# Batch 0's softmax denominators in two column halves, its values and residual ahead of batch 1's shifts, and x's bias in smaller pieces

## The diff under test

Batch 0's denominators go to two banks, 256 tokens to each, and their transpose follows in two halves. Batch 0's values come ahead of batch 1's first shift, `add_x(0)` ahead of the denominators and `add_x(1)` behind `combine(0)`. x's bias is added in three pieces at other places of GpSimd's order, and the two powers of batch 0's second normalisation follow each other. ScalarE's weight casts (`high_half`) are put in other places, `renormalise(1)` comes ahead of `base_variances(0)`, and three warm-up matmuls (two at the front, one behind batch 0's first transposes) are taken out.

```diff
--- before.py
+++ after.py
@@ -48,7 +48,7 @@
 E = 16
 I = 128
 K = 4
-WARM = (9, 3)
+WARM = (9, 1)
 TOP = 8
 SCALE = 1.0 / float(HD) ** 0.5
 EPS = 1e-5
@@ -195,9 +195,10 @@
         QUERY_STEPS = ((0, slice(0, N // 2), bank[0], bank[1]), (0, slice(N // 2, N), bank[4], bank[5]),
                        (1, slice(0, N // 2), bank[0], bank[6]), (1, slice(N // 2, N), bank[1], bank[7]))
         SC = [bank[2:6], [bank[6], bank[7], bank[0], bank[1]]]
-        DEN = [bank[2], bank[6]]
-        OV = [bank[3], bank[1]]
-        WO = [[bank[4], bank[2]], [bank[1], bank[1]]]
+        FIRST_DEN = [bank[2], bank[5]]
+        DEN = bank[6]
+        OV = [bank[4], bank[1]]
+        WO = [[bank[3], bank[2]], [bank[1], bank[1]]]
         XNT = [[bank[5], bank[3]], [bank[6], bank[6]]]
         LGP = [bank[4], bank[1]]
         GTP = [bank[7], bank[6]]
@@ -334,13 +335,14 @@
                                         par("token_mask").unsqueeze(1).to_broadcast([P, NB, SQ]),
                                         ALU.mult).then_inc(mxd_pool, 1)
 
-            def add_bias(b):
-                if b:
+            def add_bias(i):
+                b, lo, hi = NORM_STEPS[i]
+                if b == 0:
+                    pool.wait_ge(xl_made, hi)
+                else:
                     pool.wait_ge(xl1_made, T)
-                else:
-                    pool.wait_ge(xl_made, T)
-                nc.gpsimd.tensor_tensor(x_sb[:, b], x_sb[:, b],
-                                        row_sb[:, 0:D].unsqueeze(1).to_broadcast([P, T, D]),
+                nc.gpsimd.tensor_tensor(x_sb[:, b, lo:hi], x_sb[:, b, lo:hi],
+                                        row_sb[:, 0:D].unsqueeze(1).to_broadcast([P, hi - lo, D]),
                                         ALU.add).then_inc(xb_made, 1)
 
             def split(e):
@@ -376,14 +378,16 @@
             pool.wait_ge(pk_in, 16)
             nc.gpsimd.tensor_scalar(LESS[:], par("group_mask").unsqueeze(2).to_broadcast([P, HG, KV]), -1.0,
                                     None, ALU.mult).then_inc(less_made, 1)
+            pool.wait_ge(rows_in, 32)
+            add_bias(0)
             power(2)
+            pool.wait_ge(xl1_made, T)
+            add_bias(1)
             spread_maximum(0)
             spread_maximum(1)
             spread_maximum(2)
             spread_maximum(4)
             spread_maximum(5)
-            pool.wait_ge(rows_in, 32)
-            add_bias(0)
             spread_maximum(6)
             spread_maximum(7)
             pool.wait_ge(pk2_in, 16)
@@ -392,13 +396,13 @@
             nc.gpsimd.tensor_tensor(wgs[:, E:2 * E], par("wg"), wgs[:, 0:E].bitcast(FP32),
                                     ALU.subtract).then_inc(wgl_made, 1)
             power_12(0)
+            power_12(1)
             pool.wait_ge(b1_in, 16)
             nc.gpsimd.tensor_scalar(b1p[:], b1_sb[:, E:2 * E], 1.0, None, ALU.add).then_inc(b1p_made, 1)
             nc.gpsimd.tensor_scalar(lmb[:], b1_sb[:, E:2 * E], -1.0, LIMIT, ALU.mult, ALU.add).then_inc(lmb_made, 1)
-            power_12(1)
             for e in range(4):
                 split(e)
-            add_bias(1)
+            add_bias(2)
             pool.wait_ge(gate_made, 1)
             for e in range(4, 7):
                 split(e)
@@ -476,9 +480,15 @@
                                         ALU.mult).then_inc(mxd_dve, 1)
 
             def invert(b):
-                dve.wait_ge(den_psum, b + 1)
-                nc.vector.transpose(den[:], DEN[b][:]).then_inc(den_made, 1)
-                dve.wait_ge(den_made, b + 1)
+                if b:
+                    dve.wait_ge(den_psum, 3)
+                    nc.vector.transpose(den[:], DEN[:]).then_inc(den_made, 1)
+                    dve.wait_ge(den_made, 3)
+                else:
+                    for i, cols in enumerate(HALVES):
+                        dve.wait_ge(den_psum, i + 1)
+                        nc.vector.transpose(den[:, cols], FIRST_DEN[i][:, cols]).then_inc(den_made, 1)
+                    dve.wait_ge(den_made, 2)
                 nc.vector.reciprocal(rc[:], den[:].rearrange("p (n j d) -> p n j d", j=HG, d=HD)[:, :, :, 0]
                                      ).then_inc(rc_made, 1)
                 dve.wait_ge(rc_made, b + 1)
@@ -496,7 +506,7 @@
 
             def residual_1():
                 dve.wait_ge(wo_psum, len(NORM_STEPS))
-                dve.wait_ge(xb_made, B)
+                dve.wait_ge(xb_made, len(NORM_STEPS))
                 nc.vector.tensor_tensor(x1[:, 1], WO[1][0][:].rearrange("p (t c) -> p t c", c=D), x_sb[:, 1],
                                         ALU.add).then_inc(x1_made, 1)
 
@@ -658,8 +668,8 @@
                 moments_2(i)
                 variances_2(i)
             renormalise(0)
+            renormalise(1)
             base_variances(0)
-            renormalise(1)
             low_part(0)
             low_part(1)
             dve.wait_ge(rows_in, 32)
@@ -822,19 +832,18 @@
             query(3)
             for n in SHIFTS[0:G]:
                 exponential(n)
-            for e in range(3):
+            for e in range(4):
                 high_half(e)
             exponential(4)
-            high_half(3)
             exponential(5)
-            for e in range(4, 7):
-                high_half(e)
+            high_half(4)
             exponential(6)
             keep_x1(0)
+            high_half(5)
             exponential(7)
             keep_x1(1)
-            high_half(7)
-            high_half(8)
+            for e in range(6, 9):
+                high_half(e)
             high_part(0)
             high_half(9)
             high_part(1)
@@ -935,19 +944,24 @@
                 nc.tensor.matmul(SC[b][g][:], LESS[:].rearrange("p j k -> p (j k)"), mxd[:, g], start=False, stop=True,
                                  skip_group_check=True).then_inc(shifted_psum, 1)
 
-            def denominator(b, g):
-                if b == 0:
-                    pe.wait_ge(keys_made, 1)
-                pe.wait_ge(pr_made, G if b else max(2, SHIFTS.index(g) + 1))
-                if b:
-                    pe.wait_ge(pr_made, B * G)
-                inst = nc.tensor.matmul(DEN[b][g * GD:(g + 1) * GD, :], KEYS[:].rearrange("p j d -> p (j d)"),
-                                        pr[:, b, g], start=True, stop=True)
-                if g == SHIFTS[G - 1 + b * G] - b * G:
+            def first_denominator(g, i):
+                pe.wait_ge(keys_made, 1)
+                pe.wait_ge(pr_made, max(3 if i else 2, SHIFTS.index(g) + 1))
+                inst = nc.tensor.matmul(FIRST_DEN[i][g * GD:(g + 1) * GD, HALVES[i]],
+                                        KEYS[:].rearrange("p j d -> p (j d)"), pr[:, 0, g, HALVES[i]],
+                                        start=True, stop=True)
+                if g == SHIFTS[G - 1]:
                     inst.then_inc(den_psum, 1)
 
+            def denominator(g):
+                pe.wait_ge(pr_made, B * G)
+                inst = nc.tensor.matmul(DEN[g * GD:(g + 1) * GD, :], KEYS[:].rearrange("p j d -> p (j d)"),
+                                        pr[:, 1, g], start=True, stop=True)
+                if g == G - 1:
+                    inst.then_inc(den_psum, 1)
+
             def values(b, g):
-                pe.wait_ge(pr_made, B * G if b else max(2, SHIFTS.index(g) + 1))
+                pe.wait_ge(pr_made, B * G if b else G)
                 inst = nc.tensor.matmul(OV[b][g * GD:(g + 1) * GD, :], VBD[:, b, g].rearrange("p j d -> p (j d)"),
                                         pr[:, b, g], start=True, stop=True)
                 if g == SHIFTS[G - 1 + b * G] - b * G:
@@ -956,11 +970,11 @@
             def add_x(i):
 
                 _, lo, hi = NORM_STEPS[i]
+                pe.wait_ge(xb_made, i + 1)
                 if i == 0:
-                    pe.wait_ge(xb_made, 1)
-                    pe.wait_ge(pr_made, G)
-                else:
-                    pe.wait_ge(den_made, 1)
+                    pe.wait_ge(pr_made, 2)
+                else:
+                    pe.wait_ge(den_made, 2)
                 nc.tensor.matmul(WO[0][i][:, lo * P:hi * P], ident, x_sb[:, 0, lo:hi].rearrange("p t c -> p (t c)"),
                                  start=True, stop=False, skip_group_check=True)
 
@@ -1036,7 +1050,7 @@
                 elif e == 1:
                     pe.wait_ge(gT_made, 1)
                 else:
-                    pe.wait_ge(den_made, 2)
+                    pe.wait_ge(den_made, 3)
                 for t in range(T):
                     last = nc.tensor.transpose(GB[e][:, t * P:(t + 1) * P],
                                                gate[:, 0, t, e:e + 1].to_broadcast([P, P]), ident)
@@ -1130,24 +1144,27 @@
             scores(1)
             for n in SHIFTS[1:G]:
                 shift(n)
-            for g in SHIFTS[0:G]:
-                denominator(0, g)
-            shift(4)
+            add_x(0)
+            for i in range(2):
+                for g in SHIFTS[0:G - 1]:
```

(13 more changed lines are left out.)

## What the kernel has to compute

```python
x = x + _L0_xattn_ref(_layernorm(x, axis=-1), ctx_768, Wq, bq, Wk, bk, Wv, bv, Wo, bo)
x = x + _L0_ffn_ref(_layernorm(x, axis=-1), norm_scale, wg, bg, w1, b1, w2, b2)

# attention: 16 heads of 8
attn = jnp.einsum('bihd,bjhd->bhij', q, k) * SCALE
attn = jax.nn.softmax(attn, axis=-1)
out = jnp.einsum('bhij,bjhd->bihd', attn, v)
return out.reshape(B, NQ, IN_DIM) @ Wo.T + bo

# experts
xn = xf * jax.lax.rsqrt(jnp.mean(xf * xf, axis=-1, keepdims=True) + EPS) * norm_scale
logits = xn @ wg + bg
vals, idx = jax.lax.top_k(logits, K)
gates = jax.nn.softmax(vals, axis=-1)
h = jnp.einsum('th,ehd->etd', xn, w1) + b1[:, None, :]
a = jnp.minimum(h[..., ::2], LIMIT)
b = jnp.clip(h[..., 1::2], -LIMIT, LIMIT)
s = a * jax.nn.sigmoid(ALPHA * a) * (b + 1.0)
y = jnp.einsum('eti,eih->eth', s, w2) + b2[:, None, :]
t = jnp.einsum('eth,te->th', y, gate_full)
```

## Baseline

| | |
|---|---|
| time, median of 3 runs | 113.16 us (113.05 to 113.54) |
| time of the profiled execution | 112.83 us |
| its span, first to last instruction | 111.0 us |
| TensorE matmul busy | 105.3 us, 95% |
| VectorE busy | 90.4 us, 81% |
| ScalarE busy | 56.4 us, 51% |
| GpSimd busy | 37.9 us, 34% |
| granted TensorE clock, mean | 1.000 |
| share of TensorE in the chain that ended last | 92% |

### Its profile

How to read it: one execution, slowest core, us unless ns; L and a number is a source line. 1 busy time by engine, 2 the same in 40 slices (tenths; PEclk the granted TensorE clock), 3 DMA queues, 4 the chain that set the end, 5 groups by cost and what they waited for, 6 DMA issues and landing times.

```text
span 111.0 us, 1506 instructions
## 1 busy us (share of the span) xinstructions
PE 105.3 (95%) x431; PEld 65.6 (59%) x431; DVE 90.4 (81%) x216; ACT 56.4 (51%) x106; POOL 37.9 (34%) x55
## 2 busy tenths in 40 slices
PE   5999999799999999999999999999999999999990
PEld 2553433557575766577666746666666666666640
DVE  0597987967999899268999997888977888788871
ACT  4133675957979272995489524227622442223300
POOL 1162999699099719960460000004000000000000
PEclk9999999999999999999999999999999999999999
DMA  2868990000002877504100039895354320000002
GB/s 67 292 172 283 326 337 24 3 6 0 0 0 76 280 278 281 142 15 120 60 0 0 3 70 256 220 299 155 113 187 139 100 86 0 0 0 0 0 0 94
DMA packets 8551, 12.44 MB, mean 112 GB/s; under 512 B 1072, under 2 KB 3904, under 8 KB 8544
## 3 DMA queue, kind: packets, MB, share of 16 engines
q1 hardware_dynamic: 8256, 12.05, 35.8%
q10 hardware_dynamic: 288, 0.32, 0.8%
HBM read 11.77 MB, written 0.59 MB: 111 GB/s over the span
## 4 chain that ended last, share of the span: by engine, by line
PE 92%; ACT 3%; DVE 1%; issue 1%; DVEq 0%; ACTq 0%
PE bank L1101 24%; PE bank L1061 14%; PE bank L1062 14%; PE bank L1065 13%; PE bank L890 5%; PE bank L944 3%; PE bank L935 2%; PE bank L923 2%; PE bank L1053 2%; PE bank L951 2%; PE bank L914 1%; PE bank L904 1%; PE bank L1041 1%; PE bank L973 1%; ACT pr L744 1%; ACT xh L769 1%
## 5 line engine op out<-in xcount | busy, mean ns | idle before, releaser
L794 ACT ACTIVATE ge<-bank,b_sb 128x512 f32<-128x512 f32 x32 | 21.8, 683 | 30.3 <-PE bank L1065 30.3
L1061 PE MATMUL bank<-xh,w1h 128*128 128x512 f32 x64 | 34.8, 544 | 0.0
L1101 PE MATMUL bank<-sg,w_sb 128*128 128x512 f32 x62 | 31.4, 593 | 0.0
L1062 PE MATMUL bank<-xh,w1l 128*128 128x512 f32 x64 | 25.5, 398 | 0.0
L1065 PE MATMUL bank<-xlo,w1h 128*128 128x512 f32 x64 | 25.3, 395 | 0.0
L626 DVE SCALAR_TENSOR_TENSOR sg<-ge,pg 128x512 f32<-128x512 f32 x31 | 22.0, 711 | 1.2 <-ACT ge L794 1.0
L599 DVE TENSOR_SCALAR bt<-bank,b1p 128x512 f32<-128x512 f32 x24 | 18.0, 748 | 5.5 <-PE bank L1065 5.5
L1061 PEld LDWEIGHTS bank<-xh,w1h 128*128 128x128 f32 x64 | 12.1, 189 | 8.4 <-DVE bt L599 3.4
L1062 PEld LDWEIGHTS bank<-xh,w1l 128*128 128x128 f32 x64 | 12.1, 189 | 6.5 <-issue 5.0
L616 DVE SCALAR_TENSOR_TENSOR pg<-bt,gates 128x512 f32<-128x512 f32 x23 | 15.7, 683 | 0.0
L1101 PEld LDWEIGHTS bank<-sg,w_sb 128*128 128x128 f32 x62 | 11.6, 188 | 4.3 <-issue 1.7
(11 more groups left out here) (111 smaller groups left out, 118.9 us busy)
## 6 DMA issues: line engine op xcount, KB each, us to landing
gates<-gate_rows SPq DMA_DIRECT2D x29, 256.0 KB, 4.2
w_sb<-in_w SPq DMA_DIRECT2D x4, 512.0 KB, 6.7
w_sb<-in_w SPq DMA_DIRECT2D x4, 256.0 KB, 7.0
x_sb<-in_x SPq DMA_DIRECT2D x2, 256.0 KB, 3.5
out<-o_sb SPq DMA_DIRECT2D x1, 256.0 KB, 3.5
out<-o_sb SPq DMA_DIRECT2D x2, 128.0 KB, 1.8
cx<-in_ctx ACTq DMA_DIRECT2D x1, 160.0 KB, 3.4
pk<-in_first ACTq DMA_DIRECT2D x1, 148.5 KB, 4.0
```

Source lines behind the costliest of these rows:

```text
L794: nc.scalar.activation(ge[n % NS][:], HA[n % 2][:], ACT.Gelu_apprx_sigmoid, bias=b1_sb[:, n % E:n % E + 1]).then_inc(ge_made, 1)
L1061: nc.tensor.matmul(dst[:], high, xh[:, b], start=True, stop=False)
L1062: nc.tensor.matmul(dst[:], low, xh[:, b], start=False, stop=False)
L1101: nc.tensor.matmul(ACC[b][:], w2_sb[:, e], sg[n % NS][:], start=False, stop=last, skip_group_check=True).then_inc(down_done, 1)
```

## Expected

TensorE runs matmuls back to back from about 26 us, so only an earlier expert loop can win. The steps were summed to a start 0.0 to 0.4 us earlier, likeliest 0.15 us: 113.0 us, range 112.4 to 113.6 us.

## Measured

Run time stayed within half a per cent, down by 0.29%.

The changed kernel took 112.85 us (median of 20 runs, 112.54 to 113.12), the kernel before beside it 113.27 us (20 runs, 112.79 to 113.64). The ratio is 0.9971, 95% interval 0.9958 to 0.9984: faster, by 0.29%, or about 0.33 us. Every ratio here is taken over all runs in the fast state, so that it is not the quotient of the two medians (here 0.9963), and one run of the kernel before at 117.28 us with a granted clock of 0.97 is left out of the ratios. The profiled execution took 113.10 us with a span of 111.3 us; it is one of the slower ones of the changed kernel, so its span must not be set against the 111.0 us of before.

The account below looks back on a forecast made before the run.

Parts of the forecast that it names:

- batch 1's four denominators: On TensorE after the eighth exponential: 1.39 us, the last step to release the loop, starting within 0.1 us of before.
- The eighth exponential: Batch 1's last exponential, behind two copies and a 0.4 us weight cast: about 21.7 us in place of 21.54 us.
- The halves: Batch 0's denominators in halves: half of VectorE's 0.72 us transpose hides, so the reciprocal comes about 0.4 us earlier.
- the new order: Batch 1's shifts stand behind the 1.06 us values on TensorE; shifts 6 and 7 at about 20.1 and 20.9 us.
- The step on the second half: The second half's 0.73 us normalisation comes some 0.7 us earlier through the powers together; little of this is passed on.
- The front: Start of the kernel: two warm-up matmuls taken out save about 0.1 us.

Follow-up runs that it names:

- the changed kernel with the long warm-up: Changed kernel with three warm-up matmuls in place of one ahead of the first transposes; 113.10 us against 113.22 us for the kernel before, ratio 0.9995.

## Review

### Why the prediction held in time and missed in its steps

The forecast was 113.0 us in a range of 112.4 to 113.6 us, with no change clear of 0.5% as the likeliest case; 112.85 us and a ratio of 0.9971 are inside. That the time fits is partly luck: the steps that the forecast counted add up, as measured, to a loss, and a saving that it did not count made up for it.

**The main cause of the gain was not in the forecast.** It carried batch 1's four denominators over with the 1.39 us that they took before. The rewrite of `denominator` also drops a redundant wait: each of the four had waited for four exponentials and then for eight, on the same semaphore. With one wait each they take 1.06 or 1.07 us in every trace; with two they took 1.39, 1.56 and 1.56 us in three traces, and they began 0.14 to 0.15 us behind the last exponential in place of 0.04 to 0.05 us. They stand on the chain to the expert loop, behind the last exponential. With the second wait put back into the changed kernel it took 113.52 us against 112.99 us for the changed kernel beside it, 0.53 us more, and its ratio to the kernel before was 1.0026 (1.0008 to 1.0043): without the dropped wait the change would have been a loss. Its loop then started 16.17 us behind the first of VectorE's maxima in place of 15.58 us. The Trainium skill, "Perfetto Trace Analysis", section "Identifying Dependency Chains", says that instructions waiting on multiple engines may have EventSemaphore instructions inserted in front of them for the additional wait conditions. If the same holds for two waits on one engine's semaphore, as here, it would explain why the eight weight loads are spread out (0.39 + 0.15 + 0.14 us with two waits, 0.16 us with one); no trace here shows such instructions, so this is argued, not shown.

**The eighth exponential came later than forecast.** The forecast put it at 21.7 us in place of 21.54 us, 0.16 us later. Measured from the first of VectorE's maxima (L467 before, L471 after; the part ahead of it varies from execution to execution) it moved from 11.06 us to 11.43 us, 0.37 us later. The step that failed is the count of what stands in front. The forecast said that the exponential keeps two copies and a weight cast ahead of it. In fact one copy stood between the seventh and the eighth exponential and still does, and the cast is new there: it has 0.30 us in the chain. The other 0.07 us were there already at the seventh exponential (10.38 us in place of 10.31 us). With the cast moved behind the copy of x1's second half the eighth exponential came 0.30 us and the loop 0.29 us earlier (ratio 0.9959, 0.9942 to 0.9976). Batch 1's denominators, which were to start within 0.1 us of where they did, started 12.09 us behind the first maximum in place of 11.82 us.

**The halves were worth less than forecast, and the new order used them up.** Batch 0's denominators in two column halves were to bring the reciprocal about 0.4 us earlier, as half of VectorE's 0.72 us transpose would be hidden. Measured from the first maximum, VectorE finished turning the denominators round at 7.39 us in place of 7.62 us: 0.23 us. The first half began 0.29 us earlier (6.61 us in place of 6.90 us), and the two halves took 0.78 us from start to end in place of 0.72 us. Those 0.23 us were on the path in the changed kernel, whose seventh exponential waits for `combine(0)` and `add_x(1)`, and these for VectorE (0.57 us of idle TensorE). But in the kernel before VectorE was not what held that exponential; TensorE's own queue was. So the split shortened a wait that the new order had made, and the seventh exponential still came 0.07 us later. The halves without the new order, and the new order without the halves, weren't run. With neither of them, the kernel before with the single waits, the two powers together, the second half normalised ahead of the base's variances and one warm-up less between the transposes had the same ratio as the whole change (0.9982 for both, side by side; 0.9961 to 1.0002 and 0.9963 to 1.0000).

**The step on the second half was right.** Its normalisation was to come some 0.7 us earlier thanks to the two powers of GpSimd together, with little of it passed on. VectorE did both halves of batch 0's second normalisation in one stretch, ended by 24.11 us, 13.28 us behind the first maximum in place of 13.89 us, so 0.6 us earlier; ScalarE's first high part still came right behind the transposes that wait for batch 1's denominators, 13.62 us behind the first maximum against 13.68 us. Little was passed on because the denominators ended last, as forecast. It mattered all the same: where the kernel before got the single waits alone, the late second half and two warm-ups took the saving back, and the stretch to the loop stayed at 15.60 us against 15.63 us.

**The front.** About 0.1 us was forecast from two warm-up matmuls less. The kernel before without these two had a ratio of 0.9997 (0.9983 to 1.0012), and 4.52 us from the first normalised tile to the first maximum against 4.51 us: nothing.

**The sum.** From the first maximum to the loop: +0.37 us at the last exponential, -0.33 us in the denominators and -0.09 us between the exponential and the denominators' start (0.14 us before, 0.05 us after) give -0.05 us: 15.63 us became 15.58 us. Against the 15.79 us of the trace in which the double waits took longer (the kernel before with two warm-ups less at the front) it is -0.21 us. Where the second wait is put back and the denominators take 1.56 us in both kernels, the changed one takes 16.17 us against 15.79 us: the 0.38 us more are those of the last exponential. The ratios, 0.9971 and 0.9982 in two comparisons, say -0.33 and -0.20 us.

**What stays open.** How often an execution has the longer of the two double-wait times isn't known from three traces. And the warm-ups aren't quite settled: the changed kernel with the long warm-up had 0.9995 (0.9981 to 1.0009), against 0.9971 and 0.9982 without, while its trace shows the same 4.52 and 15.59 us. In the profiled execution of the changed kernel the second group of context matmuls took 421 ns each in place of 275 ns and the stretch from the first normalised tile to the first maximum 4.79 us; with the second wait put back it took even 4.97 us. In both, the first transposes started at 6.69 us, 0.65 and 0.82 us behind the start of the first normalised tile in place of 0.47 to 0.59 us in the other traces, so that there TensorE's own work held them up. The granted clock reads 1.00 in all of these traces, so they don't say why. Two warm-up matmuls more would add to it in such an execution; no trace with the long warm-up caught one, and a small gain from the short warm-up isn't ruled out.

### What to carry to other kernels

Read the waits in a rewritten helper as closely as its arithmetic: a second wait on the same semaphore, already implied by the first, cost four short matmuls 0.4 to 0.6 us, start and length together, because they stood on the chain. A step split for overlap pays only by what it takes off the wait that ended last before; here the split took 0.23 us off a wait that the new order had put on the chain, and one 0.30 us cast ahead of the last exponential cost more than that. And when a chain gets shorter, look for the next one at once: where the kernel before got only the part of the change behind the last exponential, the loop started 0.36 us earlier than in the changed kernel, and the router's gates became the wait.

### What the runs showed of the hardware

VectorE's small subtraction in the router (128x16, two SBUF inputs) ends 0.03 to 0.05 us behind GpSimd's addition of x's bias to batch 1 in each of the eight traces in which it starts while that addition runs. In four of them (the kernel before, the changed kernel's second trace, the changed kernel with the weight cast behind the eighth exponential, and the kernel before with only what the change does behind that exponential) it took 0.32, 0.40, 0.72 and 0.86 us and ended at 27.64, 27.61, 27.62 and 27.70 us; the addition ended at 27.61, 27.57, 27.59 and 27.67 us. In the ninth trace, of the changed kernel with the second wait put back, the addition was over at 28.01 us when the subtraction started, and it took 0.17 us. The rows of the first and the third of these, and of the changed kernel with the second wait put back:

```profile
26.32 1.29 POOL L342 TENSOR_TENSOR x_sb<-x_sb,row_sb 128x512 f32<-128x512 f32 x1
...
27.32 0.32 DVE L561 TENSOR_TENSOR td<-top 128x16 f32<-128x16 f32 x1
```

```profile
26.30 1.29 POOL L344 TENSOR_TENSOR x_sb<-x_sb,row_sb 128x512 f32<-128x512 f32 x1
...
26.90 0.72 DVE L571 TENSOR_TENSOR td<-top 128x16 f32<-128x16 f32 x1
```

```profile
26.72 1.29 POOL L344 TENSOR_TENSOR x_sb<-x_sb,row_sb 128x512 f32<-128x512 f32 x1
...
28.22 0.17 DVE L571 TENSOR_TENSOR td<-top 128x16 f32<-128x16 f32 x1
```

So an earlier loop did not bring earlier gates (VectorE began to write them at 29.92, 29.86, 29.87 and 29.95 us in the four traces): the subtraction was held until GpSimd was done. The Trainium skill, "GPSIMD Engine Reference", section "1. Specifications", says that GpSimd shares its SBUF interfaces with VectorE and contends with VectorE instructions that have two SBUF inputs; the trace agrees with that. Moving the addition elsewhere wasn't tried.
